# Layer 3's new state goes node-major by 32-bit transposition, without halves; the second attention's first scores stand between its last sums

## What was changed

Layer 3's new state is no longer split into halves (`final`): TensorE transposes `HT` itself, in 32 bits, and waits for the state (`h`) instead of its low half. The first pair's scores are taken between the sums of the last rounds (`opening`), with their scaled copy on ScalarE and their maximum on VectorE ahead of the last sum. The features of pair 0 stand behind the first transposition. The norms of the last four groups go from ScalarE to VectorE (`late_norm`), and their turns to feature-major one pair later. ScalarE's norm step no longer takes the wait for the scale ahead of the mask.

```diff
-        def gru_pipelined(eng, body, norm_step, tail=None):
+        def gru_pipelined(eng, body, norm_step, tail=None, opening=None):
...
                 norm_step(p, p % 2, 1 - u, lambda k: 0 <= p - k < PAIRS)
+                if opening and (j, u) == (n + 1, 0):
+                    opening()
...
-                body(j, j % 2, lambda k: j - k < n, lambda u: with_norm(j, u))
+                body(j, j % 2, lambda k: j - k < n, lambda u: with_norm(j, u), final=True)
...
-            return [NG - 4 + 2 * (i - 1) + u for u in range(2)] if i in (1, 2) else []
+            return [NG - 4 + 2 * (i - 2) + u for u in range(2)] if i in (2, 3) else []
...
                 for u, g in enumerate(left_over(i)):
-                    eng.wait_ge(L1["norm"], at(g))
-                    if i == 2:
-                        eng.wait_ge(S["ptev"], at(u))
+                    eng.wait_ge(L1["late"], g - NG + 5)
+                    eng.wait_ge(S["ptev"], at((i - 2) * 2 + u))
                     x_transpose(flat(X[:, g]), 4 + u).then_inc(L1["tr"], 1)
...
-                if i == 1:
-                    eng.wait_ge(L1["y"], ALL)
-                    eng.wait_ge(L1["xt"], at(NG - 5))
-                    features(0)
...
+                    if i == 1:
+                        eng.wait_ge(L1["y"], ALL)
+                        eng.wait_ge(L1["xt"], at(NG - 5))
+                        features(0)
+                if live(0) and i > 1:
                     features(i)
...
+                if i == 1:
+                    features(1)
...
+            def to_features(g):
+                eng.wait_ge(L1["norm"], at(g))
+                eng.wait_ge(L1["xt"], at(g, 1))
+                x_transpose(flat(X[:, g]), 3).then_inc(L1["tr"], 1)
+
             def norm_step(p, h, u, live):
                 if live(2):
-                    g = (p - 2) * 2 + u
-                    eng.wait_ge(L1["norm"], at(g))
-                    eng.wait_ge(L1["xt"], at(g, 1))
-                    x_transpose(flat(X[:, g]), 3).then_inc(L1["tr"], 1)
+                    to_features((p - 2) * 2 + u)
                 if live(0):
                     g = p * 2 + u
-                    eng.wait_ge(GR["hl"], at(g) + LAYERS * NG)
+                    eng.wait_ge(GR["h"], at((LAYERS - 1) * NG + g))
                     eng.wait_ge(L1["y"], at(g, 1))
-                    for b in range(GB):
-                        mm(PS[:, 2, cols(b)], TP[:, g, 0, cols(b)], idh[:], start=True, stop=False)
-                        last = mm(PS[:, 2, cols(b)], TP[:, g, 1, cols(b)], idh[:], start=False, stop=True)
-                    last.then_inc(L1["sum"], 1)
+                    x_transpose(HT[:, g, :], 2).then_inc(L1["sum"], 1)
...
-            gru_pipelined(eng, gru_round, norm_step, lambda u: first_transpose(NG - 2 + u))
-            eng.wait_ge(L1["xt"], at(1))
-            second_attention(0, lambda k: k <= 0)
-            norm_step(PAIRS - 1, 1, 1, lambda k: k >= 0)
+
+            def first_scores():
+                eng.wait_ge(L1["xt"], at(1))
+                second_attention(0, lambda k: k <= 0)
+
+            gru_pipelined(eng, gru_round, norm_step, lambda u: first_transpose(NG - 2 + u), first_scores)
+            norm_step(PAIRS - 1, 1, 1, lambda k: k == 0)
+            to_features(NG - 5)
...
+            def smaller(i):
+                S = G2
+                for u in range(2):
+                    g = i * 2 + u
+                    eng.wait_ge(S["e"], at(g))
+                    if i == 0:
+                        eng.wait_ge(GR["zd"], at(LAYERS * NG - 2 + u))
+                    eng.wait_ge(S["gmx"], at(g, 2))
+                    eng.wait_ge(S["exp"], at(g, 2))
+                    copy(WK[:, 4 + u, :], PS[:, u, :], 0.2).then_inc(S["small"], 1)
...
+                if live(0) and i == 1:
+                    smaller(i)
...
+                if live(0) and i != 1:
+                    smaller(i)
...
-                    if live(2):
+                    if live(2) and not final:
...
+            def to_features(g):
+                eng.wait_ge(L1["tr"], at(g))
+                copy(TF(g), PS[:, 3, :]).then_inc(L1["xt"], 1)
+
+            def kind_mask(g):
+                eng.wait_ge(L1["sum"], at(g))
+                eng.activation(NP[:, g, 1, :], CT[:, g, :], ACT.Square, bias=mone[:, 0:1]).then_inc(L1["ztf"], 1)
+
+            def norm_step(p, h, u, live):
+
+                if live(2):
+                    to_features((p - 2) * 2 + u)
+                if live(0):
+                    kind_mask(p * 2 + u)
+                if u and live(1):
+                    second_norm(p * 2 - 2)
+                if not u and live(2):
+                    second_norm(p * 2 - 3)
...
+            gru_pipelined(eng, gru_round, norm_step, lambda u: first_state(NG - 2 + u),
+                          lambda: second_attention(0, lambda k: k <= 0))
...
             eng.preload_act_table(ACT.Exp)
-            second_attention(1, lambda k: k <= 1)
-            for u in range(2):
-                second_norm(NG - 2 + u)
-            for i in range(2, PAIRS):
+            kind_mask(NG - 1)
+            to_features(NG - 5)
+            for i in range(1, PAIRS):
                 second_attention(i, lambda k: k <= i)
...
+            def scores_max(k):
+                S = G2
+                for u in range(2):
+                    g = k * 2 + u
+                    eng.wait_ge(S["small"], at(g))
+                    eng.wait_ge(S["exp"], at(g, 2))
+                    tt(WK[:, 4 + u, :], PS[:, u, :], WK[:, 4 + u, :], ALU.max).then_inc(S["leaky"], 1)
+                for u in range(2):
+                    g = k * 2 + u
+                    eng.wait_ge(S["leaky"], at(g))
+                    eng.tensor_reduce(gmx[:, u * GB:(u + 1) * GB], b4(WK[:, 4 + u, :]), AX.X, ALU.max,
+                                      negate=True).then_inc(S["gmx"], 1)
+
             def second_attention(i, live):
                 S = G2
-                if live(1):
-                    for u in range(2):
-                        g = (i - 1) * 2 + u
-                        eng.wait_ge(S["small"], at(g))
-                        eng.wait_ge(S["exp"], at(g, 2))
-                        tt(WK[:, 4 + u, :], PS[:, u, :], WK[:, 4 + u, :], ALU.max).then_inc(S["leaky"], 1)
-                    for u in range(2):
-                        g = (i - 1) * 2 + u
-                        eng.wait_ge(S["leaky"], at(g))
-                        eng.tensor_reduce(gmx[:, u * GB:(u + 1) * GB], b4(WK[:, 4 + u, :]), AX.X, ALU.max,
-                                          negate=True).then_inc(S["gmx"], 1)
+                if live(1) and i > 1:
+                    scores_max(i - 1)
...
-                    if live(2):
+                    if live(2) and not final:
...
+            def late_norm(g):
+                p, h, u = g // 2, g // 2 % 2, g % 2
+                eng.wait_ge(L1["y"], at(g))
+                eng.wait_ge(L1["shift"], at(p))
+                for b in range(GB):
+                    k = u * GB + b
+                    last = eng.tensor_scalar(X[:, g, b, :], HT[:, g, cols(b)], rstd[:, h, k:k + 1], shift[:, h, k:k + 1],
+                                             ALU.mult, ALU.add)
+                last.then_inc(L1["late"], 1)
+
+            scores_max(0)
             norm_step(PAIRS - 1, 1, 1, lambda k: k >= 0)
...
-            for i in range(PAIRS):
+            for g in range(NG - 4, NG - 2):
+                late_norm(g)
+            for i in range(1, PAIRS):
                 second_attention(i, lambda k: k <= i)
+                if i == 2:
+                    for g in range(NG - 2, NG):
+                        late_norm(g)
...
             for h in range(2):
                 if h == 0:
                     gru_round(LAYERS * PAIRS - 1)
+                else:
+                    eng.wait_ge(L1["norm"], at(NG - 5))
...
```

More of the change, by code:

```diff
@@ L184, in graph_kernel @@
         GR = sems("gr", "kq q rg zg hn gi r z qh ql hh hl t1 t2 n d zd h")
-        L1 = sems("l1", "sum xt ztf" + TAIL)
+        L1 = sems("l1", "sum xt ztf late" + TAIL)
         G2 = sems("g2", "e wh pt pv small leaky gmx exp ptev whev rden ht ru neg eu res" + TAIL)
@@ L524, in second_attention @@
                         last.then_inc(S["pt"], 1)
-                if live(0) and i > 0:
+                    if i == 1:
[3 more added lines that the diff above has]
+                if live(0) and i > 1:
                     features(i)
@@ L535, in second_attention, with gru_round @@
                         last.then_inc(S["pv"], 1)
-            def gru_round(j, h, live, norm_part=None, kinds=False):
+                if i == 1:
+                    features(1)
+            def gru_round(j, h, live, norm_part=None, kinds=False, final=False):
                 for u in range(2):
@@ L802, in second_attention, with gru_round @@
                         copy(WK[:, 8 + u, :], PS[:, 4 + u, :]).then_inc(S["ptev"], 1)
-                if live(0):
-                    for u in range(2):
```

(25 more changed lines are left out.)

## The program it belongs to

```python
# block 1
A = (adj != 0).astype(x.dtype); h = x
for i in range(3):
    m = jnp.einsum('bnd,de->bne', h, weight[i])
    aggr = jnp.einsum('bst,bsd->btd', A, m)
    gi, gh = aggr @ w_ih.T + b_ih, h @ w_hh.T + b_hh     # each split in three: r, z, n
    r, z = sigmoid(i_r + h_r), sigmoid(i_z + h_z)
    n = tanh(i_n + r * h_n)
    h = (1.0 - z) * n + z * h
x = layernorm(x + h)
# block 2
Wh = jnp.einsum('bnd,de->bne', x, W)
e = leaky_relu((Wh @ a1)[:, :, None] + (Wh @ a2)[:, None, :], 0.2)
alpha = softmax(where(adj > 0, e, -1e9), axis=-1)
x = layernorm(x + elu(jnp.einsum('bij,bjd->bid', alpha, Wh)))
```

## Where the time went without the edit

| what | before |
|---|---|
| time, median of 3 runs | 548.31 us (546.64 to 548.43) |
| the profiled execution's own time | 547.02 us |
| its span in the profile | 545.2 us |
| busy: TensorE, VectorE, ScalarE, GpSimd | 456.2, 436.0, 408.6, 322.2 us |
| mean granted clock of TensorE | 0.919 of full speed |
| granted clock, 370 to 380 us | 0.59 |

### Its profile

How to read it: one execution, slowest core, us unless ns; L and a number is a source line. 1 busy time by engine, 2 the same in 40 slices (tenths; PEclk the granted TensorE clock), 3 DMA queues, 4 the chain that set the end, 5 groups by cost and what they waited for, 6 DMA issues and landing times.

```text
span 545.2 us, 10868 instructions
## 1 busy us (share of the span) xinstructions
PE 456.2 (84%) x3131; PEld 314.6 (58%) x3131; DVE 436.0 (80%) x990; ACT 408.6 (75%) x974; POOL 322.2 (59%) x400
## 2 busy tenths in 40 slices
PE   2667999968979999999999799877789996787761
PEld 1555878854535555555555455436678885676661
DVE  2995799994578888888889989885459998777972
ACT  2884788865758888666667698986799999737774
POOL 1000088989746666666666656774104888898772
PEclk9986999988979999999999989996899998786975
DMA  9960004352433323333331000000000000002232
GB/s 226 289 161 1 1 3 78 40 79 51 67 77 59 58 58 59 58 58 58 58 59 19 3 1 0 1 2 0 1 0 2 1 2 1 1 1 59 77 99 80
DMA packets 79633, 26.57 MB, mean 49 GB/s; under 512 B 53472, under 2 KB 79584, under 8 KB 79584
## 3 DMA queue, kind: packets, MB, share of 16 engines
q1 hardware_dynamic: 78096, 25.25, 21.7%
q10 hardware_dynamic: 1488, 0.72, 0.5%
HBM read 9.18 MB, written 4.19 MB: 25 GB/s over the span
## 4 chain that ended last, share of the span: by engine, by line
PE 32%; DVE 20%; POOL 14%; ACT 13%; issue 9%; POOLq 0%; DVEq 0%; ACTq 0%
PE PS L360 31%; DVE WK L961 5%; POOL ipow L1285 5%; DVE stats L971 4%; ACT WK L789 3%; POOL X L1297 3%; ACT WK L773 2%; ACT WK L895 2%; POOL WK L1324 2%; POOL WK L1321 2%; DVE HT L1138 2%; DVE mdif L976 1%; ACT TP L681 1%; ACT WK L681 1%; DVE stats L1170 1%
## 5 line engine op out<-in xcount | busy, mean ns | idle before, releaser
L1285 POOL TENSOR_TENSOR ipow<-pvar,half 128x8 f32<-128x8 f32 x32 | 56.1, 1754 | 140.7 <-DVE pvar L961 140.7
L360 PE MATMUL PS<-TP,HW 128*128 (+1 forms) x432 | 112.8, 389 | 11.3 <-DVE WK L961 10.3
L360 PE MATMUL PS<-WK,CW 128*128 128x512 f16 x432 | 111.0, 385 | 0.0
L1321 POOL TENSOR_TENSOR WK<-HT,WK 128x512 f32<-128x512 f32 x48 | 62.6, 1303 | 57.5 <-ACT WK L824 54.4
L681 ACT ACTIVATE WK<-PS 128x512 f32<-128x512 f32 (+1 forms) x128 | 71.3, 600 | 16.4 <-PE PS L360 11.1
L1324 POOL TENSOR_TENSOR WK<-WK 128x512 f32<-128x512 f32 x48 | 74.1, 1544 | 3.8
L360 PEld LDWEIGHTS PS<-WK,CW 128*128 128x128 f16 (+1 forms) x432 | 43.0, 99 | 53.1 <-issue 3.9
L1148 DVE TENSOR_TENSOR TP<-HT,TP (+1 forms) x48 | 57.3, 1194 | 19.1 <-ACT TP L681 17.7
L360 PEld LDWEIGHTS PS<-TP,HW 128*128 128x128 f16 x432 | 41.1, 99 | 52.9 <-DVE TP L1148 11.6
L1297 POOL TENSOR_SCALAR X<-WK,rstd,shift 128x128 f32<-128x128 f32 x128 | 70.5, 566 | 1.7
L370 PE MATMUL PS<-idf,X 128*128 128x128 f32 x256 | 42.7, 303 | 22.2 <-POOL X L1297 7.8
(11 more groups left out here) (124 smaller groups left out, 1004.2 us busy)
## 6 DMA issues: line engine op xcount, KB each, us to landing
WK<-in_adj_dram SPq DMA_DIRECT2D x16, 256.0 KB, 5.3
X<-in_x_dram SPq DMA_DIRECT2D x16, 256.0 KB, 5.5
out_dram<-WK SPq DMA_DIRECT2D x16, 256.0 KB, 2.3
NP<-TP SPq DMA_TRANSPOSE x48, 3.1
NP<-in_L_gnn_w_ih_dram ACTq DMA_DIRECT2D x1, 192.0 KB, 4.3
NP<-in_L_gnn_w_hh_dram ACTq DMA_DIRECT2D x1, 192.0 KB, 5.7
NP<-in_L_gnn_weight_dram ACTq DMA_DIRECT2D x1, 192.0 KB, 6.8
NP<-in_L_gnn_W_dram ACTq DMA_DIRECT2D x2, 64.0 KB, 3.1
```

The source lines that it names most:

```text
L360: return eng.matmul(o, lhsT, rhs, start=start, stop=stop, skip_group_check=True)
L1285: tt(ipow[:, h, :], pvar[:, h, :], half[:], ALU.pow).then_inc(S["pw"], 1)
L1321: tt(WK[:, 10 + u, :], HT[:, g, :], WK[:, 6 + u, :], ALU.subtract).then_inc(GR["d"], 1)
```

## Timing with the edit

Faster: a run takes 2.5% less time than it did.

The kernel after takes 533.65 us (median of 4 runs, 533.14 to 534.23) against 547.55 us before (4 runs, 546.64 to 548.43): ratio 0.9747, 95% interval 0.9723 to 0.977, a gain of 13.9 us. The profiled execution took 533.14 us.

The account below looks back on a forecast made before the run. In the rounds no engine is full; the state's chain between VectorE and ScalarE ties them, with TensorE the next bound. Rounds, handover, exponentials and norms: 548.3 - 5 - 6.5 - 1.5 + 1 = 536.3 us, range 530.5 to 542.5.

Parts of the forecast that it names:

- Rounds with sums: Recurrent rounds carrying sums and norms: dropping layer 3's halves gives 0.7 us for each of seven rounds, 5 us in all.
- Handover, the last sum: Handover to second attention: first scores moved under the last state updates; of 4.5 + 3.0 us, 6.5 us gained.
- Features out from ahead of the second scores: Handover: features (3.01 us) leave the place before the second scores; counted as 3.0 us within the 6.5 us.
- Exponentials: Second attention: starting the exponentials earlier adds perhaps 1.5 us of gain.
- Four norms on VectorE: Norms moved from ScalarE to VectorE, two into rounds where VectorE has no slack: about 1 us lost.
- The way to slower: Rounds give nothing, low-clock first scores delay statistics 5.8 us, norms add 2 us: 550.5 us; slower by over 0.3%: 0.05.

## Afterwards

### Why the total was right and its parts were not

The prediction was 536.3 us (530.5 to 542.5), faster by 12.0 us; measured were 533.65 us, faster by 13.9 us (ratio 0.9747, 0.9723 to 0.977). The rounds gave 3.5 us where 5 were said. The handover and the pairs behind it gave 9.4 us where 6.5 + 1.5 - 1 = 7.0 were said: the new order alone, with the halves kept, gave 5.3 there, and leaving out the halves gave 4.1 there that the sum did not have. That errors of 1.5 and 1.7 us too much and 4.1 us too little largely cancelled is luck.

The main cause of the gain is the handover to the second attention. From the new state of group 13 to the second pair's scores the kernel before took 25.81 us and the kernel after 12.45 us; 4.0 of these 13.4 us were given back over the next three pairs. The rounds gave 3.5 us.

- **Rounds with sums: said 5 us, with TensorE as the next bound.** That the halves tied VectorE to ScalarE and that their wait would go was right; the wait (0.70 us before) is gone. But rounds came down only from 76.33 to 72.88 us between the states of groups 0 and 13, and the next bound was not TensorE, which is busy 10.3 of 11.6 us after. The 11.80 of 12.00 us before, which were read as nearly full (two rounds ahead of the other stretch, not one), hold more than one round of TensorE's work. Where it waits for nothing, its half rounds start 5.35 us apart, 10.7 us a round. TensorE in the kernel before:

```profile
322.48 0.60 PE L370 MATMUL PS<-idf,X 128*128 128x128 f32 x4
...
327.83 0.60 PE L370 MATMUL PS<-idf,X 128*128 128x128 f32 x4
```

The bound is a loop: the new state and the statistics on VectorE (343.33 to 349.26 us, with no wait between), the power and scale on GpSimd (2.7 us), the state update behind them in GpSimd's order, and the first new state of the next round (354.87 us), 11.5 us in all. GpSimd's timeline in the kernel after, where the power waits 3.14 us for the statistics, and VectorE's first new state of the next round (start, duration, line, operation, and in brackets the wait):

```profile
342.02 1.27 POOL L1344 TENSOR_TENSOR WK<-WK 128x512 f32<-128x512 f32 x1
343.25 1.27 POOL L1341 TENSOR_TENSOR WK<-HT,WK 128x512 f32<-128x512 f32 x1
...
349.34 2.02 POOL L1305 TENSOR_TENSOR ipow<-pvar,half 128x8 f32<-128x8 f32 x1 [3.14 <-DVE pvar L961]
...
352.21 1.27 POOL L1341 TENSOR_TENSOR WK<-HT,WK 128x512 f32<-128x512 f32 x1
353.56 1.28 POOL L1344 TENSOR_TENSOR WK<-WK 128x512 f32<-128x512 f32 x1
...
354.87 1.74 DVE L1142 TENSOR_TENSOR HT<-WK 128x512 f32<-128x512 f32 x1 [1.52 <-POOL WK L1344]
```

With GpSimd's power moved behind the first half of the state update the rounds take 10.4 us, TensorE is busy all of it, and the kernel takes 527.88 us. TensorE is the bound after that loop. The move also brought VectorE's new state back from 1.74 to 0.68 us, and by itself that would, as an estimate from these figures, shorten the loop from 11.5 to 10.5 us, close to TensorE's 10.4. So the run shows the loop; how its gain divides between the power and the shorter state stays open.

- **Handover, the last sum: said that VectorE's 4.49 us of idle time ahead of the last sum, and 3.0 us of features, make 6.5 us.** This counted a wait in full that is felt in part, and left out another. With the first scores of the kernel after moved a half round back, the last sum came 6.7 us behind the last state rather than 4.48 (8.08 before), and the kernel took 1.1 us more (534.79 us), about half of the 2.2 us. The second scores were also held up by the transposes of two left-over groups ahead of them, which waited for norms on ScalarE (2.24 and 0.88 us of TensorE's idle time before); the prediction did not have them. Put back to their old places, with their norms still on VectorE, they cost 5.4 us (539.08 us); TensorE's wait is then 4.99 us, so this is likely more than they cost before. What the features' move brought by itself no run shows.

- **Halves at the handover: not in the sum at all.** With the halves taken away and the old order kept, the kernel took 539.48 us, 8.0 us less: 3.5 us in the rounds and 4.1 us from state 13 to the second scores. The copy of each new state on ScalarE waited for that state (0.84 us) with the norms behind it; without the copy the norm starts 1.65 us behind the state and not 2.91 us. Keeping only the last pair's states whole, in the kernel before, brought nothing measurable (546.64 us, ratio 0.9961 to 1.0013), so most of the gain comes from the states before. That ScalarE's copy is what counts there, and not VectorE's subtraction or the clock, is read from the trace and not shown by a run. The order alone, with halves, took 540.84 us: the two parts of the change are worth about the same.

- **Features out from ahead of the second scores: right that they leave, wrong that it is for good.** They come again behind the second scores: from these to the third it is 11.86 us after (372.56 to 384.42) and 10.22 us before (389.04 to 399.26). Part of the term was only moved.

- **Exponentials: said 1.5 us for an earlier start.** They start 14.2 us behind the state of group 13 and not 24.3 (374.29 us, and 387.52 before), but no run moves them alone, so the term stays open.

- **Four norms on VectorE: said 1 us lost.** The second two take 2.10 us, and VectorE still waits 0.28 us for ScalarE behind them, so there they seem to cost nothing; behind the first two it waits 0.40 us for TensorE. What slows the third and fourth pairs is, by the timelines and not by a run, the left-over groups' transposes (1.04 us) and ScalarE's copies of them (1.08 us), now a pair later.

- **The way to slower, first scores at a low clock ahead of the last sums:** it did not come. They ran at the full clock, 3.93 us (364.37 to 368.30), and the sum of group 15 waited for VectorE (1.65 us), not for them. Its own terms, 548.3 and 2 us, make 550.3 us and not 550.5.

The clock took part. In the kernel before TensorE idled 2.37 us from 365.5 and 3.09 us from 369.8, and the granted clock fell to half, the 1.2 GHz level; in the kernel after its longest waits there are 1.10 and 1.65 us and the clock stays at 2.4 GHz. The same five microseconds, before and then after (the stretch and its length; busy us of TensorE, its weight loads, VectorE, ScalarE and GpSimd; then the granted clock, 0.50 and 1.00 of full speed, and two columns on DMA):

```profile
370.00:375.00 5.00, 2.15 (x13) 2.03 (x14) 3.97 (x12) 3.78 (x9) 3.76 (x3) 0.50 0.00 0
```

```profile
370.00:375.00 5.00, 3.70 (x23) 2.88 (x24) 4.93 (x13) 4.97 (x12) 2.30 (x4) 1.00 0.02 5
```

First scores (5.67 us before, 3.93 after) and features of pair 0 (2.84 and 1.89) show what it gave back: 2.7 us, part of the 9.4. The Trainium skill, "TensorE: Matmul & The Clock Gate", Part 1, says that "the default state is throttled, and activity releases the throttle"; the two rows agree.

### What to carry to other kernels

When a stage hands over to the next, look from the first work of the next stage backwards on its engine, and list all that stands ahead of it in program order with what each piece waits for; the longest idle time nearby (here 4.49 us) need not be the price: a last sum that came 2.2 us later cost 1.1 us. An operation that waits for a late value and stands ahead of others in an in-order engine delays all of them, so taking it away can gain far from where its own time was. Where two engines are both nearly full in a loop, name the chain that closes the loop before naming the next bound.

### What the runs showed of the hardware

VectorE's sum of two SBUF operands (the new state) takes 0.69 us alone and 1.74 us in six of the eight rounds of the kernel after, because GpSimd, released from its wait for ScalarE, begins its next subtraction (343.25 to 344.52 us) just ahead of it (343.33): counted from GpSimd's end the sum finishes in 0.55 us. In the kernel before one round had this (308.77 us, 1.74 us); in the others the state took 0.68 to 0.69 us, and GpSimd's subtraction took 1.37 to 1.70 us in four of them where it takes 1.27 alone. So VectorE lost 1.05 us of its saving again in five more rounds: from a new state to the end of the statistics it takes 5.93 us in the kernel after (343.33 to 349.26) and 5.96 us before (345.79 to 351.75), and the whole round, to the next new state but one, takes 11.54 and 11.57 us. With the power between the two halves of the update, VectorE's state is back at 0.68 us. The Trainium skill, "SBUF — State Buffer", section "Who interferes with whom", states that a VectorE instruction with two SBUF inputs contends with a GpSimd instruction that reads SBUF, and that issue order decides who blocks; these rows agree.
